# A recommendation model's kernel: both top layers from fp32r splits over 128 samples to plain fp32 over 32 samples in four column tiles

## The chip, the cores and the metric

One NeuronCore of a Trainium2 chip runs the kernel. The metric is the device time of one execution in microseconds. A core has five engines that are used here: TensorE (PE, its weight loads PEld), VectorE (DVE), ScalarE (ACT), GpSimd (POOL) and SyncE (SP), and DMA queues that SP and POOL fill.

## The reference

A model of DLRM form for 512 samples. Three small dense layers turn 13 numbers of a sample into a vector x of 128. From 26 tables of 12500 rows one row of 128 is fetched for each sample. All pairs of the 27 vectors give 351 dot products; they and x go through two layers of 1024 and one of 1.

```python
x = relu(dense_x @ bot_w0.T + bot_b0)      # 13 -> 512
x = relu(x @ bot_w1.T + bot_b1)            # 512 -> 256
x = relu(x @ bot_w2.T + bot_b2)            # 256 -> 128
ly = vmap(lambda W, idx: W[idx])(emb_W, lS_i)          # 26 tables
T = concatenate([x[:, None, :], transpose(ly, (1, 0, 2))], axis=1)
Z = einsum('bid,bjd->bij', T, T)
R = concatenate([x, Z[:, _LI, _LJ]], axis=1)           # 128 + 351 = 479
z = relu(R @ top_w0.T + top_b0)            # 479 -> 1024
z = relu(z @ top_w1.T + top_b1)            # 1024 -> 1024
p = sigmoid(z @ top_w2.T + top_b2)         # 1024 -> 1
```

## The kernel before

The samples are taken in four tiles k of 128, and each tile in four blocks of 32 (m runs over 16 blocks). POOL issues 104 indirect DMAs of 128 rows, 13 for a pair of blocks, that is 6.5 for a block (L286), into a buffer that holds two pairs. Every engine has its own list of instructions, written out by hand, and semaphores hold them together; so the order within an engine is the order of the code.

For each block TensorE transposes the gathered rows (`embeddings(m, h)`, L539, h = 0 with 4 of them, h = 1 with 2 or 3), ScalarE copies the first half and VectorE the second half into `vecs` (L310, L417 to L420), and TensorE makes the dot products (`gram(m)`, L550): 8 matmuls, each with 4 samples of 32 slots as 128 columns of weights and 104 moving columns, of which the 4 blocks of 26 on the diagonal are used. ScalarE and VectorE copy them to `zs` (L315, L426), two each.

For each tile the products are brought into the form the first top layer wants: 9 transposes of `zs` (`ra`, L639), copies to `feat` (L354 to L357, L473), 4 transposes of `feat` (`rb`, L645), and a split of the result into a high part `r_hi` and a low part `r_lo` in fp32r (L359, L477). `layer0` (L663) multiplies them with weights that are split in the same way: high by high, high by low and low by high, 9 matmuls of 512 columns for each half n of the 1024 outputs. The part of that layer that comes from x has been made earlier in plain fp32 (`first_layer_x`, L558) and is added by VectorE (L493). `transposes_h0` (L604) and two splits (L363, L498) prepare the second layer, `layer1` (L617): 24 matmuls of 512 columns for each half. VectorE adds the bias, takes the relu and the dot product with the last weights (`dot`, L485, L487). The end is a transpose of the sums (L710), the sigmoid (L383) and the DMA of the output.

The second half of `layer1` of tile k - 1 is held back and cut into pieces that stand between the steps of tile k (`HELD`, `HELD_AT`, `fill`); the first half is cut up between the embeddings and grams of the next tile (`back`). Weights of the top layers come in 22 pieces through a ring of 8 buffers, `stage`; ScalarE makes the high part (L305) and VectorE the low part (L412) of each.

A plain fp32 matmul shows in the trace as two pairs of weight load and matmul, one behind the other; this text calls such a pair a pass. A matmul in fp32r and a transpose are one pass.

Of the kernel before, what the change touches and what calls it, by code (L numbers as in the profile page):

```python
# [5 lines left out]
F32 = mybir.dt.float32  # L21
F32R = mybir.dt.float32r
I32 = mybir.dt.int32
# [3 lines left out]
P = 128  # L27
B = 512
TILES = B // P
# [3 lines left out]
SLOTS = 32  # L33
NF = 1 + TABLES
S = P // SLOTS
G = P // S
PB = 4
BLOCKS = 4
GB = G // BLOCKS
SB = GB * S  # L40
PAIRS = 2 * TILES
FULL = TABLES // PB
REST = TABLES - FULL * PB
GP = 2 * FULL + 1
NZ = S * TABLES
# [3 lines left out]
OFF = [sum(COUNT[:k]) for k in range(FK + 1)]  # L49
KZ = OFF[FK]  # L50
H = 1024
HC = H // P
N = 512
NH = H // N
# [8 lines left out]
STAGES = 8  # L63

PIECES = [(c, n) for n in range(NH) for c in range(FC)] + [(FC + c, n) for n in range(NH) for c in range(HC)]


def program(nc, idx, bot_first, bot_biases, bot_rest, top_w0x_t, top_w0z_t, top_b0, top_w1_t, top_b1, top_w2, top_b2, emb, out):
    with ExitStack() as ctx:
# [3 lines left out]
        def bank(name):  # L73
            return ctx.enter_context(nc.psum_tensor(name, [P, N], F32))
# [4 lines left out]

        idx_raw = sb("idx_raw", [P, TILES * TABLES], I32)  # L80
        idx_neg = sb("idx_neg", [P, TILES * TABLES], I32)
        idx_all = sb("idx_all", [P, TILES * TABLES], I32)
        idx_base = sb("idx_base", [P, TILES * TABLES], I32)
        ident = sb("ident", [P, P])
        bot_a = sb("bot_a", [DENSE, B + BOT0])
# [5 lines left out]
        bw2 = bot_c[:, C0 * BOT1:].rearrange("p (c n) -> p c n", n=D)  # L91
        w0x = sb("w0x", [P, H])
        b1_all = sb("b1_all", [P, H])
        b1_parts = sb("b1_parts", [P, N], F32R)
        ones_f = sb("ones_f", [P, P])
        ones = sb("ones", [P, P], F32R)
        w2_row = sb("w2_row", [P, H])
        b2_col = sb("b2_col", [P, 1])
        stage = sb("stage", [P, STAGES, N])
        w_hi = sb("w_hi", [P, FC + HC, H], F32R)  # L100
        w_lo = sb("w_lo", [P, FC + HC, H], F32R)

        rows = sb("rows", [P, 2 * GP, D])
        vecs = sb("vecs", [P, G, S, SLOTS])
        x_t = sb("x_t", [P, B])
        xpart = sb("xpart", [P, TILES, H])
        zs = sb("zs", [P, NF, G])
        feat = sb("feat", [FC * G, S, KZ])
        r_hi = sb("r_hi", [KZ, FC, S, G], F32R)
        r_lo = sb("r_lo", [KZ, FC, S, G], F32R)  # L110
        h0 = sb("h0", [P, H])
        h0_hi = sb("h0_hi", [P, HC, P], F32R)
        h0_lo = sb("h0_lo", [P, HC, P], F32R)
        dots = sb("dots", [P, NH, TILES])
        probs = sb("probs", [TILES, P])

        bx0 = xpart[:, 0:2, :].rearrange("p a (b n) -> p (a b) n", n=B)
        bx1 = xpart[:, 2:3, :].rearrange("p a (b n) -> p (a b) n", n=B)
        b0_row = h0
        h1 = h0  # L120

        em = [bank(f"em{i}") for i in range(2)]
        zp = ctx.enter_context(nc.psum_tensor("zp", [P, 2, N], F32))
        zz = [zp[:, i, :] for i in range(2)]
        xx = [bank(f"xx{i}") for i in range(2)]
        mm = [bank(f"mm{i}") for i in range(2)]

# [6 lines left out]
        last_in = sem("last_in")  # L134
        stage_in = [sem(f"stage_in{i}") for i in range(STAGES)]
        row_in = [sem(f"row_in{i}") for i in range(2 * GP)]
        out_done = sem("out_done")

        const_step = sem("const_step")
        consts = sem("consts")  # L140
        base_set = sem("base_set")
        base_scaled = sem("base_scaled")

        bot_mm = sem("bot_mm")
        xp_mm = sem("xp_mm")
# [5 lines left out]
        h0_mm = sem("h0_mm")  # L151
# [4 lines left out]
        w_hi_done = sem("w_hi_done")  # L156
        b1_hi_done = sem("b1_hi_done")
# [3 lines left out]
        r_hi_done = sem("r_hi_done")  # L161
        h0_hi_done = sem("h0_hi_done")
# [3 lines left out]
        ones_set = sem("ones_set")  # L166
        zeroed = sem("zeroed")
        bot_dve = sem("bot_dve")
        w_lo_done = sem("w_lo_done")
        b1_lo_done = sem("b1_lo_done")  # L170
        em_dve = sem("em_dve")
        z_dve = sem("z_dve")
        ra_dve = sem("ra_dve")
        r_lo_done = sem("r_lo_done")
        h0_done = sem("h0_done")
        h0_lo_done = sem("h0_lo_done")
        mm_read = sem("mm_read")
        dots_done = sem("dots_done")


        def cols_of(m, h):
            own = [m % 2 * FULL + i for i in (range(PB) if h == 0 else range(PB, FULL))]
            return own + [2 * FULL] if h == 1 and m % 2 == 0 else own

        def slot(m, i):
            return m // 2 % 2 * GP + i

        def vecs_of(m, first, count):
            g = m % BLOCKS * GB
            return vecs[:, g:g + GB, :, first:first + count].rearrange("p g s t -> p (g s) t")  # L190

        def em_src(h):
            n = PB if h == 0 else FULL - PB
            return em[h][:, 0:n * P].rearrange("p (t q) -> p q t", q=SB)

        def em_dst(m, h):
            return vecs_of(m, 1, PB * PB) if h == 0 else vecs_of(m, 1 + PB * PB, PB * (FULL - PB))

        def shared_src():
            a = (FULL - PB) * P  # L200
            return em[1][:, a:a + P].rearrange("p (t q) -> p q t", t=REST)

        def shared_dst(m):
            g = m % BLOCKS * GB
            return vecs[:, g:g + 2 * GB, :, 1 + FULL * PB:NF].rearrange("p g s t -> p (g s) t")

        def x_src(m):
            k, g = m // BLOCKS, m % BLOCKS * GB
            return x_t[:, k * P:(k + 1) * P].rearrange("p (s g) -> p g s", g=G)[:, g:g + 2 * GB, :]

        def x_dst(m):
            g = m % BLOCKS * GB
            return vecs[:, g:g + 2 * GB, :, 0]


        ra_banks = (*zz, xx[0])
        rb_bank = xx[1]

        def xp_bank(i, n):
            return (xx, mm)[i % 2][n]  # L220


        def z_src(s):
            q = slice(s * SLOTS, (s + 1) * SLOTS)
            return zp[q, :, 0:PB * NZ].rearrange("p b (g s f) -> p s b g f", s=S, f=TABLES)[:, s]

        def z_dst(m, s):
            q, g = slice(s * SLOTS, (s + 1) * SLOTS), m % BLOCKS * GB
            return zs[q, 1:NF, g:g + GB].rearrange("p f (b g) -> p b g f", g=PB)


        def ra_bank(k):
            return ra_banks[k // PB][0:FC * G, (k % PB) * P:(k % PB + 1) * P]

        def ra_src(k):
            return ra_bank(k).rearrange("p (s q) -> p s q", q=SLOTS)[:, :, 0:COUNT[k]]

        def rb_src():
            return rb_bank[0:KZ, 0:S * FC * G].rearrange("p (s c g) -> p c s g", c=FC, g=G)
# [3 lines left out]
        @block.sync  # L243
        def _(sp):
            sp.dma_start(idx_raw[:, :], idx).then_inc(idx_in, 16)
            sp.dma_start(bot_a[:, :], bot_first).then_inc(bot0_in, 16)
            sp.dma_start(bot_c[:, :], bot_rest).then_inc(bot2_in, 16)
            sp.dma_start(bot_b[:, :], bot_biases).then_inc(bot1_in, 16)
            sp.dma_start(w0x[:, :], top_w0x_t).then_inc(w0x_in, 16)
            sp.dma_start(b0_row[:, :], top_b0.partition_broadcast(P)).then_inc(w0x_in, 16)  # L250
            for i, (c, n) in enumerate(PIECES):
                if i >= STAGES:
                    sp.wait_ge(w_lo_done, i - STAGES + 1)
                cols = slice(n * N, (n + 1) * N)
                if c < FC:
                    sp.dma_start(stage[0:KZ, i % STAGES, :], top_w0z_t[c, :, cols]).then_inc(stage_in[i % STAGES], 16)
                else:
                    sp.dma_start(stage[:, i % STAGES, :], top_w1_t[(c - FC) * P:(c - FC + 1) * P, cols])\
                        .then_inc(stage_in[i % STAGES], 16)
                if i == 13:  # L260
                    sp.dma_start(b1_all[:, :], top_b1.partition_broadcast(P)).then_inc(last_in, 16)
                    sp.dma_start(w2_row[:, :], top_w2.partition_broadcast(P)).then_inc(last_in, 16)
                    sp.dma_start(b2_col[:, :], top_b2.partition_broadcast(P)).then_inc(last_in, 16)
            sp.wait_ge(probs_done, 1)
            sp.dma_start(out.rearrange("(t p) o -> t (p o)", p=P), probs[:, :]).then_inc(out_done, 16)
            sp.wait_ge(out_done, 16)
# [494 lines left out]
```

## Time and profile before

| | us |
|---|---|
| median of 3 runs | 168.62 (168.05 to 169.98) |
| the profiled execution's own time | 167.89 |
| its span, first to last instruction | 165.8 |
| PE busy | 148.1 (89%), 757 passes |
| POOL busy | 103.6 (63%) |
| DVE, ACT busy | 76.5, 55.2 |

The own time is 2.1 us over the span, and the median is 0.7 us over the own time. Busy time of TensorE is the union of its modelled matmul spans, so what a pass costs in a dense stretch is read from the time that a run of passes takes, not from the mean length of one.

### The profile page before, as it was taken

The numbers are of one execution on the slowest core, as the hardware profiler recorded it, in microseconds if no ns is written. First come the engines' busy times: TensorE is split into PE (matmuls) and PEld (weight loads), VectorE is DVE, ScalarE is ACT, GpSimd is POOL, SyncE is SP. The second block draws the span as 40 slices with busy tenths as digits, with TensorE's granted clock in tenths as the row PEclk, the third lists the DMA queues.
The fourth block names the chain that finished last, engine by engine and source line by source line (L and its number), as shares of the span: only waits on it lengthen the run. The fifth ranks groups of instructions, "written<-read, shape, count | busy, mean of one in ns | idle before, by whom it ended". The sixth has DMA issues, their size and how long they took to land.

```text
span 165.8 us, 2093 instructions
## 1 busy us (share of the span) xinstructions
PE 148.1 (89%) x757; PEld 112.1 (68%) x757; DVE 76.5 (46%) x173; ACT 55.2 (33%) x111; POOL 103.6 (63%) x118
## 2 busy tenths in 40 slices
PE   2999989885667899998999999899999989999994
PEld 1433345564666678887978889697879968777781
DVE  3315664978834333434348343434734353463311
ACT  3115783833432402440451244044124304312300
POOL 6777777777777777777777777777777770000000
PEclk9999999998765569999999999999999999999999
DMA  4799999852122222221222222222112220000000
GB/s 121 292 279 255 340 362 368 273 178 58 48 47 51 61 47 51 53 56 48 47 63 48 51 51 59 47 56 58 46 49 51 60 50 16 0 0 4 0 0 0
DMA packets 7667, 15.55 MB, mean 94 GB/s; under 512 B 2533, under 2 KB 2537, under 8 KB 7658
## 3 DMA queue, kind: packets, MB, share of 16 engines
q0 software_dynamic: 3328, 6.82, 16.7%
q1 hardware_dynamic: 4330, 8.61, 15.8%
q8 instruction: 6, 0.10, 0.2%
q14 instruction: 3, 0.02, 0.0%
HBM read 15.42 MB, written 0.00 MB: 93 GB/s over the span
## 4 chain that ended last, share of the span: by engine, by line
PE 73%; DMA 10%; DVE 10%; issue 2%; ACT 2%; SPq 2%; DVEq 0%
PE mm L617 26%; PE zp L550 19%; PE mm L663 11%; PE em L539 6%; DMA stage<-in_top_w0z_t 6%; DVE zs L426 4%; DMA stage<-in_top_w_t 4%; DVE w_lo L412 3%; PE zp L639 3%; PE xx L604 2%; PE mm L558 2%; PE xx L645 1%; PE xx L558 1%; ACT w_hi L305 1%; DVE vecs L417 1%
## 5 line engine op out<-in xcount | busy, mean ns | idle before, releaser
L286 POOL DMA_INDIRECT rows<-in_emb,idx_all x104 | 101.2, 973 | 31.9 <-issue 31.1
L550 PE MATMUL zp<-vecs 128*128 128x104 f32 x256 | 34.6, 293 | 8.4 <-DVE zs L426 3.4
L550 PEld LDWEIGHTS zp<-vecs 128*128 128x128 f32 x256 | 33.4, 208 | 10.8 <-issue 5.5
L315 ACT ACTIVATE zs<-zp 32x208 f32<-32x208 f32 x32 | 17.1, 533 | 41.9 <-PE zp L550 41.7
L426 DVE COPY zs<-zp 32x208 f32<-32x208 f32 x32 | 17.0, 530 | 30.3 <-PE zp L550 30.0
L617 PE MATMUL mm<-w_hi,h_lo 128*128 128x512 f32 x64 | 19.6, 413 | 0.0
L617 PE MATMUL mm<-w_hi,h_hi 128*128 128x512 f32 x64 | 19.6, 413 | 0.0
L617 PE MATMUL mm<-w_lo,h_hi 128*128 128x512 f32 x64 | 19.5, 412 | 0.0
L412 DVE TENSOR_TENSOR w_lo<-stage,w_hi 128x512 fp32r<-128x512 f32 (+1 forms) x22 | 14.6, 693 | 7.0 <-ACT w_hi L305 6.8
L539 PEld LDWEIGHTS em<-ident,rows 128*128 128x128 f32 x104 | 13.7, 149 | 6.0 <-issue 3.6
L539 PE MATMUL em<-ident,rows 128*128 128x128 f32 x104 | 16.8, 281 | 0.0
L305 ACT ACTIVATE w_hi<-stage 128x512 fp32r<-128x512 f32 (+1 forms) x22 | 13.2, 625 | 9.7 <-DMA stage<-in_top_w0z_t 8.0
L310 ACT ACTIVATE vecs<-em 128x512 f32<-128x512 f32 x16 | 10.1, 633 | 13.1 <-PE em L539 13.0
L617 PEld LDWEIGHTS mm<-w_hi,h_hi 128*128 128x128 f32 x64 | 11.0, 189 | 2.8 <-issue 1.0
L617 PEld LDWEIGHTS mm<-w_lo,h_hi 128*128 128x128 f32 x64 | 11.2, 189 | 1.8
L363 ACT ACTIVATE h_hi<-xx 128x512 fp32r<-128x512 f32 x8 | 4.8, 598 | 22.7 <-PE xx L604 22.7
L617 PEld LDWEIGHTS mm<-w_hi,h_lo 128*128 128x128 f32 x64 | 11.1, 189 | 1.7
L493 DVE TENSOR_TENSOR h<-mm,xpart 128x512 f32<-128x512 f32 x8 | 5.5, 692 | 11.1 <-PE mm L663 11.1
L571 PE MATMUL zp<-xpart,bot_c 128*128 128x512 f32 x16 | 10.1, 797 | 0.0
L417 DVE COPY vecs<-em 128x256 f32<-128x256 f32 x16 | 6.8, 423 | 6.8 <-PE em L539 5.2
L498 DVE SCALAR_TENSOR_TENSOR h_lo<-xx,h_hi 128x512 fp32r<-128x512 f32 x8 | 5.5, 685 | 8.3 <-ACT h_hi L363 8.3
L571 PEld LDWEIGHTS zp<-xpart,bot_c 128*128 128x128 f32 x16 | 3.9, 256 | 7.0 <-issue 5.0
(71 smaller groups left out, 132.0 us busy)
## 6 DMA issues: line engine op xcount, KB each, us to landing
stage<-in_top_w_t SPq DMA_DIRECT2D x16, 256.0 KB, 9.9
rows<-in_emb,idx_all POOLq DMA_INDIRECT x104, 2.7
stage<-in_top_w0z_t SPq DMA_DIRECT2D x6, 252.0 KB
bot_c<-in_bot_rest SPq DMA_DIRECT2D x1, 640.0 KB
w0x<-in_top_w0x_t SPq DMA_DIRECT2D x1, 512.0 KB, 4.6
h<-in_top_b SPq DMA_DIRECT2D x1, 512.0 KB, 7.1
b_all<-in_top_b SPq DMA_DIRECT2D x1, 512.0 KB, 6.6
w_row<-in_top_w SPq DMA_DIRECT2D x1, 512.0 KB, 6.8
```

Of the source, the lines that this page charges most:

```text
L286: nc.gpsimd.indirect_dma_start(rows[:, at, :], None, emb, bass.IndirectOffsetOnAxis(idx_all[:, c:c + 1], 0)).then_inc(row_in[at], 16)
L305: nc.scalar.activation(w_hi[0:kp, c, n * N:(n + 1) * N], stage[0:kp, i % STAGES, :], ACT.Copy)\
L310: nc.scalar.activation(em_dst(m, 0), em_src(0), ACT.Copy).then_inc(em_act, 1)
L315: last = nc.scalar.activation(z_dst(m, s), z_src(s), ACT.Copy)
L412: nc.vector.tensor_tensor(w_lo[0:kp, c, cols], stage[0:kp, i % STAGES, :], w_hi[0:kp, c, cols].bitcast(F32), ALU.subtract).then_inc(w_lo_d ...
L417: last = nc.vector.tensor_copy(em_dst(m, 1), em_src(1))
L426: last = nc.vector.tensor_copy(z_dst(m, s), z_src(s))
L539: last = nc.tensor.transpose(em[h][:, j * P:(j + 1) * P], rows[:, slot(m, i), :], ident[:, :])
L550: last = nc.tensor.matmul(zz[g // PB][:, g % PB * NZ:(g % PB + 1) * NZ], v, v[:, :, 1:NF], start=True, stop=True)
L571: last = nc.tensor.matmul(zz[m][:, :], bw1[:, c, m * P:(m + 1) * P], bx0[:, c, :], start=(c == 0), stop=(c == C0 - 1))
L617: last = nc.tensor.matmul(mm[n][:, :], (h0_hi if part == "hi" else h0_lo)[:, c, :], (w_hi if w_part == "hi" else w_lo)[:, FC + c, cols], s ...
L663: last = nc.tensor.matmul(mm[n][:, :], (r_hi, r_hi, r_lo)[a][:, c, :, :], (w_hi, w_lo, w_hi)[a][0:KZ, c, cols], start=(i == 0), stop=(i == ...
```

## The change

All work goes in 16 blocks m of 32 samples, and all products are plain fp32. Wherever the result has 32 rows or fewer for one set of weights, it is made in a 32-column tile of the array, with its output in 32 partitions of a PSUM bank, and four such matmuls with different tiles follow one another in the code: the four quarters of 1024 outputs (`layer1`, first layer), four groups of 8 samples (gram), four groups of features (`ra`). Splits of weights and activations, `stage` and its ring, `xpart` and the late bias matmul are gone; the weights lie in SBUF whole, all rows of the gathers have buffers of their own, and the bias of the first layer is a row of `w0z`. `layer1` of block m - 1 is cut into 8 chunks that stand between the steps of block m (`HELD`).

The parts of the diff stand in the order SP, POOL, ScalarE, VectorE, TensorE; `high(m)` is ScalarE's copy of 256 columns from `ht` to `h0_t`. Per block TensorE gets, in passes: `embeddings` 6.5 (full array), gram 64 (32 columns of weights, 26 moving), x part of the first layer 8 (256 moving), `ra` 18, `rb` 4 transposes (full array), first layer 24 (256 moving), `h0` 2 transposes (full array), `layer1` 64 (256 moving).

```diff
-L1_STEPS = [(a, w, c) for h in range(2) for a, w in (("hi", "hi"), ("hi", "lo"), ("lo", "hi"))
-            for c in range(PB * h, PB * (h + 1))]
-HELD = 10
-HELD_AT = {"em": 14, "z": 18, "ra": 21, "rb": len(L1_STEPS)}
+Q = 32
+S = P // Q
+BLOCKS = B // Q
+GB = Q // S
+BUFS = 4
+RA_GROUPS = ((8, 1), (7, 2), (6, 3), (5, 4, 0))
+M = FC * GB
+NJ = H // S
+NI = NJ // P
+W1_DMAS = 4
+KCS = [(i, j) for i in range(NI) for j in range(S)]
+HELD = (2, 4, 5, 6, 7, 8)
...
+            sp.dma_start(w0z.rearrange("p c n -> p (c n)"), top_w0z_t).then_inc(w0z_in, 16)
+            n = HC // W1_DMAS
+            for i in range(W1_DMAS):
+                sp.dma_start(w1[:, i * n:(i + 1) * n, :].rearrange("p c n -> p (c n)"), top_w1_t[:, i * n * H:(i + 1) * n * H])\
+                    .then_inc(w1_in[i], 16)
...
+            for m in range(BLOCKS):
+                for h in range(2):
+                    for c in cols_of(m, h):
+                        nc.gpsimd.indirect_dma_start(rows[:, c, :], None, emb,
+                                                     bass.IndirectOffsetOnAxis(idx_all[:, c:c + 1], 0))\
+                            .then_inc(row_in[2 * m + h], 16)
...
+            for m in range(BLOCKS):
+                if m > 0:
                     embeddings(m)
+                act.wait_ge(z_mm, m + 1)
...
+                nc.scalar.activation(zs[:, 1:NF, :].rearrange("p f g -> p g f"),
+                                     zb[:, 0:GB * TABLES].rearrange("p (g f) -> p g f", f=TABLES), ACT.Copy).then_inc(z_act, 1)
+                act.wait_ge(ra_mm, m + 1)
...
+                nc.scalar.activation(feat_of(0), ra_out(0), ACT.Copy)
+                nc.scalar.activation(feat_of(1), ra_out(1), ACT.Copy).then_inc(ra_act, 1)
+                act.wait_ge(l0_mm, m + 1)
...
+                nc.scalar.activation(h0[:, :], l0[:, 0:NJ], ACT.Relu).then_inc(h0_act, 1)
+                high(m)
...
+            for m in range(BLOCKS):
                 dve.wait_ge(em_mm, 2 * m + 2)
...
                 last = nc.vector.tensor_copy(em_dst(m, 1), em_src(1))
                 if m % 2 == 0:
                     nc.vector.tensor_copy(shared_dst(m), shared_src())
+                    last = nc.vector.tensor_copy(vecs[:, samples(m, 2), 0], x_t[:, m * Q:(m + 2) * Q])
                 last.then_inc(em_dve, 1)
...
+                nc.vector.tensor_copy(feat_of(2), ra_out(2))
+                nc.vector.tensor_copy(feat_of(3), ra_out(3)).then_inc(ra_dve, 1)
+                dve.wait_ge(rb_mm, m + 1)
...
+                nc.vector.tensor_copy(r[0:KZ, :, :, :], rb[0:KZ, 0:S * M].rearrange("p (s c g) -> p c s g", s=S, c=FC))\
+                    .then_inc(r_dve, 1)
+                if m > 0:
+                    dot(m - 1)
+            dot(BLOCKS - 1)
...
+            def layer1(m, first, end):
...
+                for at in range(first, end):
+                    i, j = KCS[at]
+                    c = j * NI + i
+                    if at == 0:
+                        pe.wait_ge(ht_act, m + 1)
+                        if m > 0:
+                            pe.wait_ge(l1_read, m)
...
+                    for n in range(S):
+                        last = nc.tensor.matmul(l1[n * Q:(n + 1) * Q, 0:NJ], h0_t[:, i, j, :],
+                                                w1[:, c, n * NJ:(n + 1) * NJ], start=(at == 0), stop=(at == HC - 1))
...
+            for m in range(BLOCKS):
+                layer1(m - 1, 0, HELD[0])
                 embeddings(m, 1)
+                layer1(m - 1, HELD[0], HELD[1])
+                pe.wait_ge(em_act, m + 1)
+                pe.wait_ge(em_dve, m + 1)
...
+                for g in range(GB):
+                    for s in range(S):
+                        v = vecs[:, m % BUFS * Q + s * GB + g, :]
+                        last = nc.tensor.matmul(zb[s * Q:(s + 1) * Q, g * TABLES:(g + 1) * TABLES], v, v[:, 1:NF],
+                                                start=True, stop=True)
+                last.then_inc(z_mm, 1)
+                layer1(m - 1, HELD[1], HELD[2])
...
+                for j in range(S):
+                    nc.tensor.matmul(l0[j * Q:(j + 1) * Q, 0:NJ], x_t[:, m * Q:(m + 1) * Q],
+                                     w0x[:, j * NJ:(j + 1) * NJ], start=True, stop=False)
                 pe.wait_ge(z_act, m + 1)
...
+                for t in range(max(map(len, RA_GROUPS))):
+                    for a, ks in enumerate(RA_GROUPS):
+                        if t < len(ks):
+                            k = ks[t]
+                            last = nc.tensor.matmul(ra_out(a)[:, :, INSIDE[k]:INSIDE[k] + COUNT[k]],
+                                                    zs[:, FC * k:FC * (k + 1), :], ident_s[:, :, 0:COUNT[k]],
+                                                    start=True, stop=True)
+                last.then_inc(ra_mm, 1)
+                layer1(m - 1, HELD[2], HELD[3])
+                pe.wait_ge(ra_act, m + 1)
+                pe.wait_ge(ra_dve, m + 1)
...
+                    last = nc.tensor.transpose(rb[0:KZ, s * M:(s + 1) * M], feat[:, s, :], ident[0:M, 0:M])
                 last.then_inc(rb_mm, 1)
+                layer1(m - 1, HELD[3], HELD[4])
...
+                pe.wait_ge(r_dve, m + 1)
+                for c in range(FC):
+                    k = KZ + 1 if c == 0 else KZ
+                    for j in range(S):
+                        last = nc.tensor.matmul(l0[j * Q:(j + 1) * Q, 0:NJ], r[0:k, c, :, :],
+                                                w0z[0:k, c, j * NJ:(j + 1) * NJ], start=False, stop=(c == FC - 1))
+                last.then_inc(l0_mm, 1)
+                layer1(m - 1, HELD[4], HELD[5])
+                pe.wait_ge(h0_act, m + 1)
...
+                for i in range(NI):
+                    last = nc.tensor.transpose(ht[:, i * P:(i + 1) * P], h0[:, i * P:(i + 1) * P], ident[:, :])
+                last.then_inc(ht_mm, 1)
+                if m < BLOCKS - 1:
                     embeddings(m + 1, 0)
+            layer1(BLOCKS - 1, 0, HC)
+            pe.wait_ge(fold_step, 2)
+            pe.wait_ge(dots_done, BLOCKS)
+            nc.tensor.matmul(zb[0:BLOCKS, 0:Q], dots[:, :], fold[:, :], start=True, stop=True).then_inc(lt_mm, 1)
```

## Rows read from the trace of the kernel before

**Rows 1.** The page's slices of the span, 4.1 us each, in tenths

```profile
PE   2999989885667899998999999899999989999994
POOL 6777777777777777777777777777777770000000
PEclk9999999998765569999999999999999999999999
```

**Rows 2.** Windows of the span: length, busy us per engine (instructions), granted clock, DMA share

```profile
3.20:10.30 7.10, 7.07 (x8) 2.49 (x8) 2.25 (x5) 0.69 (x1) 5.18 (x6) 1.00 0.84 303
...
37.00:56.00 19.00, 12.35 (x59) 10.91 (x58) 9.99 (x22) 6.89 (x17) 14.43 (x16) 0.67 0.21 54
...
81.00:110.10 29.10, 28.11 (x178) 23.76 (x178) 13.27 (x33) 9.05 (x20) 22.01 (x23) 1.00 0.22 53
...
139.40:165.80 26.40, 23.58 (x120) 18.06 (x118) 8.45 (x21) 4.96 (x12) 0.00 (x0) 1.00 0.00 1
```

**Rows 3.** The gathers' line and tile: durations ns min/median/max, first and last start

```profile
L286 POOL DMA_INDIRECT rows<-in_emb,idx_all x104: 940/944/1396, 4.0 to 135.6; - x104
...
L539 PE MATMUL em<-ident,rows x104: 270/272/421, 21.9 to 138.5; 128*128 128x128 f32 x104
...
DMA to landing us min/median/max: 2.5/2.7/8.0
```

**Rows 4.** The chain that ended last: start, length, what, instructions merged

```profile
23.54 0.58 ACT x_t L319
...
35.86 1.74 PE mm L558 x4
...
71.53 1.77 PE zp L550 x16
...
79.62 0.66 PE em L539 x6
...
156.97 5.64 PE mm L617 x24
```

**Rows 5.** Groups of the whole span, shapes apart: busy, mean ns of one

```profile
L550 PEld LDWEIGHTS zp<-vecs 128*128 128x128 f32 x256 | 33.4, 208 | 10.8 <-issue 5.5 <-ACT vecs L310 4.8
...
L315 ACT ACTIVATE zs<-zp 32x208 f32<-32x208 f32 x32 | 17.1, 533 | 41.9 <-PE zp L550 41.7
...
L417 DVE COPY vecs<-em 128x256 f32<-128x256 f32 x16 | 6.8, 423 | 6.8 <-PE em L539 5.2 <-ACT x_t L319 1.3
...
L363 ACT ACTIVATE h_hi<-xx 128x512 fp32r<-128x512 f32 x8 | 4.8, 598 | 22.7 <-PE xx L604 22.7
...
L477 DVE TENSOR_TENSOR r_lo<-xx,r_hi 126x128 fp32r<-126x128 f32 x12 | 2.7, 284 | 6.9 <-ACT r_hi L359 6.9
...
L419 DVE COPY vecs<-em 128x128 f32<-128x128 f32 x8 | 2.2, 281 | 0.0
L420 DVE COPY vecs<-x_t 128x64 f32<-128x64 f32 x8 | 1.9, 234 | 0.0
...
L357 ACT ACTIVATE feat<-xx 96x104 f32<-96x104 f32 x4 | 1.1, 275 | 0.0
```

**Rows 6.** Timeline of the end: start, length, engine, instruction, wait before it

```profile
142.73 0.83 PEld L639 LDWEIGHTS zp<-ident,zs 128*96 128x96 f32 x8 [0.70 <-ACT zs L315]
...
163.38 0.09 PEld L710 LDWEIGHTS zp<-ident,dots 128*4 128x4 f32 x2 [0.77 <-DVE h L487]
163.38 0.38 PE L710 MATMUL zp<-ident,dots 128*4 128x128 f32 x2 [0.48 <-DVE h L487]
163.80 0.36 ACT L383 ACTIVATE probs<-zp,b_col 4x128 f32<-4x128 f32 x1 [8.88 <-PE zp L710]
```

**Rows 7.** The page's DMA issues: count, KB each, us to landing

```profile
stage<-in_top_w_t SPq DMA_DIRECT2D x16, 256.0 KB, 9.9
...
stage<-in_top_w0z_t SPq DMA_DIRECT2D x6, 252.0 KB
```

**Rows 8.** Waits of SP's queue: us in total, times, longest

```profile
SPq L258 <- DVE w_lo L412: 17.7, 11, 5.4
```

More of the change, by code:

```diff
@@ L126, in program @@
-        mm = [bank(f"mm{i}") for i in range(2)]
+        w0z = sb("w0z", [KZ + 1, FC, H])
+        w1 = sb("w1", [P, HC, H])
+        rest = sb("rest", [P, 2 * NJ + 1])
+        b1_row, w2_row, b2_col = rest[:, 0:NJ], rest[:, NJ:2 * NJ], rest[:, 2 * NJ:2 * NJ + 1]
+        rows = sb("rows", [P, PAIRS * GP, D])
+        vecs = sb("vecs", [P, BUFS * Q, Q])
+        zs = sb("zs", [P, NF, GB])
+        feat = sb("feat", [M, S, KZ])
+        r = sb("r", [KZ + 1, FC, S, GB])
+        h0 = sb("h0", [P, NJ])
@@ L185, in slot, with samples @@
[L185 to L190, printed above, removed]
+            pair, b = divmod(m, 2)
+            first = pair * GP + b * FULL
+            own = list(range(first, first + H0G) if h == 0 else range(first + H0G, first + FULL))
+            return own + [pair * GP + 2 * FULL] if h == 1 and b == 0 else own
+        def samples(m, n=1):
+            return slice(m % BUFS * Q, (m % BUFS + n) * Q)
@@ L308, in embeddings @@
             def embeddings(m):
                 act.wait_ge(em_mm, 2 * m + 1)
+                if m == 0:
+                    act.wait_ge(cleared, 1)
+                if m >= BUFS:
+                    act.wait_ge(z_mm, m - BUFS + 1)
                 nc.scalar.activation(em_dst(m, 0), em_src(0), ACT.Copy).then_inc(em_act, 1)
-            def gram(m):
-                act.wait_ge(z_mm, m + 1)
-                for s in range(S // 2):
-                    last = nc.scalar.activation(z_dst(m, s), z_src(s), ACT.Copy)
-                last.then_inc(z_act, 1)
@@ L576, in _ @@
                 pe.wait_ge((bot_act, bot_dve)[c], 3)
[L577 removed]
+                last = nc.tensor.matmul(zb[:, :], bw2[:, c, :], bx1[:, c, :], start=(c == 0), stop=(c == C1 - 1))
                 if c == 0:
@@ L598, in _ @@
-            pe.wait_ge(mm_read, NH * (TILES - 1))
-            def transposes_h0(k, h):
-                pe.wait_ge(h0_done, 2 * k + h + 1)
-                for c in range(PB):
-                    q = PB * h + c
-                    last = nc.tensor.transpose(xx[h][:, c * P:(c + 1) * P], h0[:, q * P:(q + 1) * P], ident[:, :])
-                last.then_inc(h0_mm, 1)
-            def layer1(k, n, first, end, bias=False):
-                cols = slice(n * N, (n + 1) * N)
-                for i in range(first, end):
-                    part, w_part, c = L1_STEPS[i]
-                    if i == 0 and bias:
-                        pe.wait_ge(b1_lo_done, 1)
-                        nc.tensor.matmul(mm[n][:, :], ones[:, :], b1_parts[:, :], start=True, stop=False)
-                    if n == 0 and w_part == "hi" and c % PB == 0:
-                        pe.wait_ge(h0_hi_done if part == "hi" else h0_lo_done, 2 * k + c // PB + 1)
-                    last = nc.tensor.matmul(mm[n][:, :], (h0_hi if part == "hi" else h0_lo)[:, c, :],
-                                            (w_hi if w_part == "hi" else w_lo)[:, FC + c, cols],
-                                            start=(i == 0 and not bias), stop=(i == len(L1_STEPS) - 1))
-                if end == len(L1_STEPS):
-                    last.then_inc(l1_mm, 1)
@@ L704, in _ @@
-            for k in range(TILES):
-                front(k)
-                back(k)
-            for n in range(NH):
-                pe.wait_ge(dots_done, NH * (TILES - 1) + n + 1)
-                last = nc.tensor.matmul(zz[0][0:TILES, 0:P], dots[:, n, :], ident[:, :],
-                                        start=(n == 0), stop=(n == NH - 1))
-            last.then_inc(lt_mm, 1)
+                layer1(m - 1, HELD[3], HELD[4])
+                if m == 0:
+                    pe.wait_ge(w0z_in, 16)
```

609 lines of the change are left out of this document (170 added, 439 removed).

## The prediction

> **What bounds the kernel now.** I read the slices first: TensorE is at eight tenths or more nearly everywhere, and POOL stops at slice 33 of 40 [rows 1]. So two things run side by side, and the windows say which sets the end. In the steady part TensorE is busy 28.1 of 29.1 us for one tile of 128 samples [rows 2], that is 7.3 us per block of 32. The gathers run at their own pace from 4.0 to 135.6 us, 131.6 / 103 = 1.28 us each, 8.3 us per block, and land 2.7 us after issue, the last at 138.3; the last transpose of gathered rows starts at 138.5 [rows 3]. So TensorE, which starts late, has caught up with the gathers at the very end, and what follows, 26.4 us with POOL idle and TensorE busy 23.6 [rows 2], is the rest of the last 128 samples: their second layer alone is 48 passes. A kernel with 32 samples in flight could shorten that tail to one block's. It is only worth having if TensorE still keeps up: it must do a block in about 8.4 us (below). The sum is therefore TensorE's time per block, times fifteen.
>
> **Prices of passes.** A plain fp32 pass of 512 columns costs 1.74 / 4 = 0.435 us, an fp32r pass of 512 columns 5.64 / 24 = 0.235, a gram pass (128 weight columns, 104 moving) 1.77 / 16 = 0.111, a transpose 0.66 / 6 = 0.110 [rows 4]. Moving columns alone would make a gram pass 104 / 512 x 0.435 = 0.088, so there the weight load of 128 columns is the price, and a load of 32 columns would be a quarter, 0.028.
>
> **The change, part by part, per block.** Streams of 256 columns cost 0.217 a pass when alone. Before, layer 1 takes 192 passes x 0.235 = 45 us in all; after, 16 x 64 x 0.217 = 222 us if the tiles run one after the other and 55.6 if four run at once. So fp32 in four tiles is at best a bit dearer than the splits; all depends on how many streams run abreast, and no row of before shows two matmuls in different column tiles. The bounds are a factor of 1 and of 4. I take 4: a pass's weight load and its matmul start together with the next load right behind [rows 6], so starting an instruction takes little, and the four outputs share nothing. This is the step I am least sure of.
> - `layer1` 64 x 0.217 / 4 = 3.48; first layer, products part, 24 passes: 1.30; x part, 8 passes: 0.43. Together 5.21 (alone: 20.8).
> - gram, 64 passes: loads one after the other 64 x 0.028 = 1.8. Ends: 0.45 if four loads overlap too, 7.1 if a pass costs 0.111 whatever its size. I take 1.8, since the row shows the load as what counts.
> - `ra`, 18 passes with 1008 moving columns in all: 0.86 in a row, 0.21 four abreast, 2.0 at 0.111 a pass. I take 0.5.
> - full-array transposes: `embeddings` 6.5 x 0.110 = 0.72, `rb` 4 x 0.110 = 0.44, `h0` 0.22.
> - Work: 5.21 + 1.8 + 0.5 + 0.72 + 0.44 + 0.22 = 8.9 us.
>
> **Waits.** Now each block, not each tile, runs the whole chain gram, `zs`, `ra`, `feat`, `rb`, `r`, first layer, `h0`, `ht`. A hand-over costs about 0.2 from the start of the last short pass to ACT or DVE beyond the 0.11 it streams, and 0.13 back (for the first, the load of L710 starts at 163.38 and ScalarE at 163.80) [rows 6]; I use 0.34 for both. The copies, from [rows 5]: `zs` 0.53, two of `feat` 0.55, `r` 0.28, `h0` 0.38 and `h0_t` 0.38 (between 0.275 for 104 columns and 0.598 for 512), VectorE's embeddings 0.42, in even blocks 0.42 + 0.28 + 0.23, mean 0.67. What covers them is a chunk of `layer1`, 0.43 each:
> - `zs` 0.87 against a chunk and the x part, 0.87: 0.
> - `feat` 0.89 against one chunk: 0.45. `r` 0.62 against one: 0.2. `h0` 0.72 against one: 0.3.
> - `h0_t` 0.72 against the transposes of `embeddings(m + 1, 0)`, 0.44: 0.3. Embeddings 1.0 against two chunks: 0.15.
> Sum 1.4, so 10.3 us per block. If the cover is gone (block 0), these waits are 2.7 us. Behind a waiting TensorE the next chunks queue, and ACT and DVE wait for them; neither is near full, with some 2.4 us of copies a block each.
>
> **Changes of shape.** Between column tiles and full array the code switches six times a block, three of them not beside a wait. The tail of a pass beyond its columns is 0.38 - 0.11 - 0.11 = 0.16 us [rows 6]; so the bound is 0 to 3 x 0.16 = 0.5 us per block, 7 us in all. I take 0, as the pieces of the chain follow one another without a gap where shapes of weights change [rows 4]. The Trainium skill, page TensorEngine Tiling (Array Packing), section Key Properties, says that a change of the tiling mode, unlike a change of the tile, drains the engine; by it the forecast would be some 7 us later. No row of before tests it.
>
> **What goes or moves at no cost.** The splits of weights (L305, L412) were beside TensorE after the start; SP's 17.7 us of waits for the ring [rows 8] go. The weights are 5.7 MB either way: before, about eight pieces of 0.25 MB in flight landed 9.9 us after issue [rows 7], 0.2 MB/us, which would have all of `w1` in at about 35 us, and block 0's first chunk wants it at 33. I put this at 0, bound 0 to 4 us once. POOL issues the same 104 gathers without waits; they hardly waited before. DVE and ACT lose splits, add a few waits for buffers that are long free.
>
> **The sum.** The start is that of before: `x_t` is done at 24.1 [rows 4], since TensorE sets the bottom layers; with VectorE's copy of x, gram(0) begins at 24.6. Block 0: work 1.8 + 0.43 + 0.5 + 0.44 + 1.30 + 0.22 = 4.7, waits 2.7, and 0.44 for the next embeddings: 32.4. Fifteen blocks of 10.3: 186.9. The last `layer1` without neighbours: wait 0.7 + 3.5, less the 0.44 that has no successor: 190.7. From the last matmul to the end of the span it is 3.6, as the last DVE operation, L710, the sigmoid and the output DMA took before: 194.3. With the 2.1 outside the span 196.4; the median stood 0.7 above the profiled execution: **197 us**. Within four abreast, gram and `ra` at their low ends and waits halved give a block of 7.7 to 8.4; with drains and less than four abreast in effect 11 to 12, so 160 to 222. Two rows say that the start can cost more: TensorE's granted clock fell to 5 and 6 tenths where it waited much [rows 1], 0.67 over 37 to 56 us with 12.4 of 19 us busy [rows 2]; block 0 waits a third of its time, up to 5 us. The Trainium skill, TensorE: Matmul & The Clock Gate, Part 3, measured 3.07 times for four tiles abreast and not 4; by that estimate 5.21 would be 6.8 and the time 25 us later, at 222.
>
> **Rivals.**
> 1. *The gathers bound it, and the tail shrinks (faster).* The kernel is equal to before at 32.4 + 15 P + 7.4 = 165.8, P = 8.4 us per block; below that it wins. Place: the gram and the waits. If gram's loads overlap (0.45), `ra` is 0.21, `rb` half, and the waits halve, P is 7.7 and the end is where the last gather at 138.3 plus one block's chain (embeddings 1.3, 7.4, 0.7 + 3.5 + 3.6) puts it, 155: 158 us. For it: the column streams alone are only 5.2. Against: 190 passes instead of 47 per 32 samples. Chance 0.14.
> 2. *Only two abreast.* An fp32 matmul is two passes in the same tile, one behind the other in the code; if matmuls start strictly in order, the second waits for the first, and only then may the next tile's first start. Then a second pass overlaps with the next tile's first, never more. [rows 6] show the two passes of L710 in 0.38 us, in turn. Streams 10.4 per block, most waits covered (0.45 left): P = 14.5, and 33.7 + 218 + 0.7 + 7.0 + 3.6 - 0.4 = 263, so 266 us. The same page of the Trainium skill says in Part 3 that matmuls keep program order in start and end and only weight loads are pulled ahead, which speaks for this rival. Chance 0.25.
> 3. *It does not do what it says: tiles in turn, a fixed price per pass, or the low clock.* In turn: P = 24.5, 425 us. At 0.11 a pass for any size, 190 passes make 21 us, some 365. The 13-row matmuls at 3.2 to 10.3 us took 7.07 / 8 = 0.88 a pass, twice 0.435, which is 1.2 against 2.4 GHz though the row's granted clock reads 1.00 [rows 2]; the array is narrow here too, and four abreast at half clock gives about 16 us a block, 290. Chance 0.11.
>
> **How the numbers follow.** The forecast's case, four abreast with a block of 8.5 to 12 us, has 0.50, own range 168 to 222. Cases 1 to 3 have 0.14, 0.25 and 0.11. The range takes in the fast case from its middle on and the second: 159 to 272, which leaves case 3 and the edges, 0.2. Within 1% (what a measurement of this kernel can tell from no change) needs P inside 0.2 us: 0.03. Faster 0.14, slower 0.83.
>
> **What would show it.** Four abreast: 64 passes of `layer1` alone at the end in about 3.5 us (7 for two, 14 for one). Gram: 64 passes in about 1.8 us. The period of the blocks by the starts of gram: 10.3. TensorE waiting for `feat` about 0.45 a block, and POOL done at the same 136.5 with TensorE some five blocks behind it. Wrong it would be if the transposes of block 15 start within 2 us after the last landing (case 1), or if gram takes over 4 us (a price per pass).

## The result, and the profile of the changed kernel

| | before | changed |
|---|---|---|
| median, us | 168.34 (167.26 to 169.98, 4 runs) | 239.42 (238.47 to 239.93, 4 runs) |
| ratio | | 1.425, 95% interval 1.415 to 1.434 |
| span of the profiled execution | 165.8 | 236.6 |

Slower, as forecast, and inside the range (159 to 272), but by 71 us where 28 were forecast. The slices of the changed kernel (engines and clock in tenths) show something that the sum does not have:

```profile
PE   4998100000000047699999999999999999999992
...
POOL 6777777777777777777777500000000000000000
PEclk9999755555555555589999999999999999999998
DMA  6322227943632222222222100000000000000000
GB/s 197 96 78 75 74 77 238 317 146 94 225 107 69 78 76 76 64 55 60 48 58 59 45 4 6 0 3 6 3 3 3 3 3 3 3 3 3 4 3 0
```

A slice is now 5.9 us. TensorE does nothing for nine of them, while the DMA engines never stop: they move 77 and 78 GB/s in the first and the last of the nine, and up to 317 between, where `w1` comes in. The waits name the cause (us in total, times, longest):

```profile
PE l L445 <- DMA w0z<-in_top_w0z_t: 59.8, 1, 59.8
...
PEld l L366 <- DMA w<-in_top_w_t: 5.9, 3, 2.9
```

L445 is the first layer's products part. The page's DMA issues have the transfer, one of 1.5 MB. The four of `w1` behind it take 56.5 us from issue to landing, where the pieces of before took 9.9 [rows 7].

```profile
w<-in_top_w_t SPq DMA_DIRECT2D x4, 1024.0 KB, 56.5
...
w0z<-in_top_w0z_t SPq DMA_DIRECT2D x1, 1524.0 KB
```

The windows (length, busy us per engine, granted clock, DMA share, GB/s) show the wait, and behind it a stretch in which TensorE works at half the clock, 0.50, with more waits for `w1`:

```profile
25.90:85.60 59.70, 0.01 (x1) 0.00 (x0) 0.26 (x1) 0.00 (x0) 45.07 (x49) 0.51 0.45 142
85.60:100.00 14.40, 10.09 (x132) 4.51 (x136) 0.43 (x1) 1.40 (x3) 11.03 (x12) 0.50 0.27 75
```

So the 24 passes of the first layer take 2.83 us there, where they take 1.34 further on:

```profile
85.68 2.83 PE l L445 x24
```

POOL's gathers start at 4.0 us as before; the last starts at 132.9, where it was 135.6 [rows 3]. After the hole the chain of the changed kernel is regular; here is one block and the start of the next (start, length, what, instructions merged):

```profile
126.85 0.75 PE zb L403 x48
127.60 0.48 PE l L366 x8
128.08 0.43 PE l L413 x8
129.51 0.39 PE rb L435 x4
129.90 0.57 PE l L366 x8
130.47 1.34 PE l L445 x24
131.84 0.39 ACT h L265
132.28 0.44 PE ht L454 x2
132.72 0.44 PE em L350 x4
133.19 1.07 PE l L366 x16
134.63 1.00 PE l L366 x16
135.63 0.52 PE zb L403 x43
```

Here 24 passes of 256 columns take 1.34 us, 0.056 each, where one alone would take 0.217 by [rows 4]: nearly four run abreast, 3.9. Gram's 64 passes are done in 0.75 to 0.8 us (some of them merge into the next row, whose 8 passes take 0.48 where 8 take 0.43 elsewhere). From gram to gram it is 8.8 us (135.63 - 126.85), not the 10.3 of the sum.

### The profile page after: what moved, and what is told of

Its sections match the earlier page's. It is cut to its first block, busy times and chain, and to the rows that moved or that the text cites. A ratio compares the mean times of both kernels' runs of the same rounds, so it can differ in the third digit from the quotient of the medians.

```text
span 236.6 us, 6804 instructions
## 1 busy us (share of the span) xinstructions
PE 156.1 (66%) x3078; PEld 85.0 (36%) x3078; DVE 40.7 (17%) x140; ACT 45.4 (19%) x103; POOL 101.0 (43%) x118
## 4 chain that ended last, share of the span: by engine, by line
PE 61%; another core or an unknown queue 27%; ACT 5%; issue 4%; DMA 1%; DVE 1%; SPq 0%; ACTq 0%; DVEq 0%
PE l L366 23%; PE l L445 10%; PE em L350 6%; PE zb L403 4%; PE ht L454 3%; PE l L413 3%; PE rb L435 3%; ACT h L265 3%; PE ht L379 2%; PE ra L424 2%; ACT feat L261 2%; PE l L379 1%; DMA bot_a<-in_bot_first 1%; PE zb L373 1%
## 5 line engine op out<-in xcount | busy, mean ns | idle before, releaser
L366 PE MATMUL l<-w,h_t 128*32 128x256 f32 x1024 | 77.4, 394 | 4.7 <-DMA w<-in_top_w_t 3.7
L445 PE MATMUL l<-w0z,r 126*32 126x256 f32 (+1 forms) x384 | 25.0, 395 | 59.8 <-DMA w0z<-in_top_w0z_t 59.8
L445 PEld LDWEIGHTS l<-w0z,r 126*32 126x32 f32 (+1 forms) x384 | 11.3, 112 | 70.0 <-DMA w0z<-in_top_w0z_t 59.9
L366 PEld LDWEIGHTS l<-w,h_t 128*32 128x32 f32 x1024 | 27.2, 111 | 22.2 <-DMA w<-in_top_w_t 5.9
L255 ACT ACTIVATE zs<-zb 128x208 f32<-128x208 f32 x16 | 8.9, 555 | 46.3 <-PE zb L403 46.3
L403 PEld LDWEIGHTS zb<-vecs 128*32 128x32 f32 x1024 | 12.3, 113 | 5.6 <-issue 4.0
L403 PE MATMUL zb<-vecs 128*32 128x26 f32 x1024 | 13.1, 196 | 0.9 <-issue 0.9
L413 PE MATMUL l<-w0x,x_t 128*32 128x256 f32 x128 | 10.8, 396 | 0.0
L454 PE MATMUL ht<-ident,h 128*128 128x128 f32 x32 | 7.3, 310 | 1.6 <-ACT h L265 0.5
L424 PE MATMUL ra<-ident,zs 128*24 128x104 f32 (+8 forms) x288 | 7.7, 218 | 0.5 <-ACT zs L255 0.5
## 6 DMA issues: line engine op xcount, KB each, us to landing
w<-in_top_w_t SPq DMA_DIRECT2D x4, 1024.0 KB, 56.5
```

What stands on the lines that cost most here:

```text
L255: nc.scalar.activation(zs[:, 1:NF, :].rearrange("p f g -> p g f"), zb[:, 0:GB * TABLES].rearrange("p (g f) -> p g f", f=TABLES), ACT.Copy) ...
L366: last = nc.tensor.matmul(l1[n * Q:(n + 1) * Q, 0:NJ], h0_t[:, i, j, :], w1[:, c, n * NJ:(n + 1) * NJ], start=(at == 0), stop=(at == HC - 1))
L403: last = nc.tensor.matmul(zb[s * Q:(s + 1) * Q, g * TABLES:(g + 1) * TABLES], v, v[:, 1:NF], start=True, stop=True)
L413: nc.tensor.matmul(l0[j * Q:(j + 1) * Q, 0:NJ], x_t[:, m * Q:(m + 1) * Q], w0x[:, j * NJ:(j + 1) * NJ], start=True, stop=False)
L424: last = nc.tensor.matmul(ra_out(a)[:, :, INSIDE[k]:INSIDE[k] + COUNT[k]], zs[:, FC * k:FC * (k + 1), :], ident_s[:, :, 0:COUNT[k]], start ...
L445: last = nc.tensor.matmul(l0[j * Q:(j + 1) * Q, 0:NJ], r[0:k, c, :, :], w0z[0:k, c, j * NJ:(j + 1) * NJ], start=False, stop=(c == FC - 1))
```

## The experiments

### Why `w0z` comes 60 us late

What sets this transfer apart is its row count: `w0z` has 126 rows of weights and one for the bias, 127. The first run gives it 128 rows, the last one of zeros that no matmul reads.

```diff
-        w0z = sb("w0z", [KZ + 1, FC, H])
+        w0z = sb("w0z", [P, FC, H])
-    w0z = np.zeros((KZ + 1, FC, H), w0.dtype)
+    w0z = np.zeros((P, FC, H), w0.dtype)
-        "top_w0z_t": w0z.reshape(KZ + 1, FC * H),
+        "top_w0z_t": w0z.reshape(P, FC * H),
```

> The weights w0z padded from 127 to 128 rows with a row of zeros that no matmul reads; all else as in the changed kernel. Theory A (a transfer of 127 rows is not shared out over the 16 DMA engines, so that it goes row by row): 128 rows are shared out, the 59.8 us wait before the first layer goes to under 2 us, the low clock behind it too, and the time is 22.3 + 7.4 for block 0 + 15 x 8.76 + 9 + 2.8, about 173 us. Rival B (the transfer is slow because it is one large one of 1.5 MB with rows of 12 KB): the wait stays at 55 to 60 us and the time at 239.

172.23 us, 1.020 times before (1.012 to 1.028), so about 2% slower. With one row more the transfer takes 9.1 us from issue to landing, no wait on it is left, and the clock keeps its 9:

```profile
PEclk9999999999999999999999999999999999999998
DMA  4999982212212222223122222232222200000000
GB/s 117 384 372 401 392 310 58 56 47 61 54 51 60 52 52 61 53 52 64 46 56 59 51 57 55 50 65 47 50 66 49 57 10 4 4 0 6 4 0 0
...
w0z<-in_top_w0z_t SPq DMA_DIRECT2D x1, 1536.0 KB, 9.1
```

The first layer of block 0 now starts at 26.65, 59 us earlier:

```profile
26.65 1.54 PE l L445 x24
```

Next, 127 rows in three transfers with rows of 4 KB:

```diff
-            sp.dma_start(w0z.rearrange("p c n -> p (c n)"), top_w0z_t).then_inc(w0z_in, 16)
+            for c in range(FC):
+                sp.dma_start(w0z[:, c, :], top_w0z_t[:, c * H:(c + 1) * H]).then_inc(w0z_in, 16)
```

> Still 127 rows, but in three transfers of 4 KB a row (one for each c). Theory A: the row count decides, three times one engine, the same 1.5 MB by one engine, a wait of 50 to 65 us and a time of 230 to 245 us (unless the three fall on different engines: then a third of it, some 200 us). Rival B: smaller rows and transfers are fast, the wait goes to under 5 us, 173 us.

237.11 us in one run; the wait stays:

```profile
PEld l L446 <- DMA w0z<-in_top_w0z_t: 56.6, 1, 56.6
```

So neither the size of a transfer nor the length of its rows is the cause, and cutting it in three gives no more speed. Then 126 rows and 1:

```diff
+            sp.dma_start(w0z[0:KZ].rearrange("p c n -> p (c n)"), top_w0z_t[0:KZ, :]).then_inc(w0z_in, 16)
+            sp.dma_start(w0z[KZ:KZ + 1].rearrange("p c n -> p (c n)"), top_w0z_t[KZ:KZ + 1, :]).then_inc(w0z_in, 16)
```

> 126 rows and the last row as a transfer of its own. Theory A in its form 'an even division over up to 16 engines': 126 = 14 x 9, so 14 engines, the wait under 3 us, 173 us. Theory A in its form 'all multiples of 16 and nothing else': still one engine, wait 55 to 60 us, 239 us. Rival B: as the changed kernel, 239 us.

176.81 us in one run, and no wait on `w0z`. So the row count need not be a multiple of 16; 126 is also the height of the pieces of before [rows 7]. The run is 4.6 us above e1, and 4.0 of it lie in block 0, where the granted clock fell (0.71 from 22 to 31 us, and 24 passes of the first layer took 2.82 us where e1 has 1.54). Last, the 127 rows at the end of SP's queue:

> The transfer of 127 rows is issued after those of w1 and of the last biases. Theory A: w1 is in before block 0 is through and the waits on it (3.7 us) go, but w0z takes its 64 us all the same, from about 20 us, so first layer at 80 to 90 us and a time of 230 to 240 us. Rival C (w0z is only starved by w1, which shares the queue, and would be fast alone): w0z lands some 5 us after w1, at 35 to 45 us, and the time is 185 to 195 us.

237.54 us in one run, and the wait is longer though every other transfer is in:

```profile
PE l L445 <- DMA w0z<-in_top_w0z_t: 65.6, 1, 65.6
```

It had nothing to compete with but the gathers, which move 50 to 60 GB/s. The DMA packets in the trace show how it went: the 127 rows of 12 KB start one behind the other, 0.56 us apart and 0.5 us long each, from 20.0 to 90.5 us, and that is 22 GB/s. The 128 rows of e1 all start between 6.2 and 11.1 us, many at once; in the changed kernel the 127 take from 6.8 to 84.4. The order of the queue is not the cause, but a slow transfer ahead of `w1` delays `w1` too: 56.5 us to landing in the changed kernel, 15.5 in e1, 11.5 here. The Trainium skill, page DMA: Bandwidth & Descriptors, in the section on why a DMA increments its semaphore by 16, says that the number of engines of such a DMA is the largest one up to 16 that divides its outer dimension, and gives 127 partitions as a case for one engine; the four runs agree (128, 126 and 1, three times 127, 127 last), and so do the packets, one row at a time.

### What four tiles abreast are worth

Both runs start from e1. In turn: the tile is the outer loop, and each step of four matmuls has one tile (block 0 also waits for all of `w1`).

```diff
-                for at in range(first, end):
-                    i, j = KCS[at]
-                    c = j * NI + i
+                for step in range(first, end):
...
+                    n = step // 2
+                    for at in range(step % 2 * 4, step % 2 * 4 + 4):
+                        i, j = KCS[at]
+                        c = j * NI + i
```

> With w0z in 128 rows (e1_rows128, 172.2 us). The same 32 matmuls of the second layer per block, but the tile is the outer loop: each step between other work has the same column tile four times, so that nothing can run beside it. Theory A (the speed comes from four streams abreast): the 64 passes cost 0.217 each, 13.9 us for 3.5, 10.4 more per block less some 0.9 of waits that are then covered, 315 to 340 us, and 13.9 us for the last layer alone. Rival B (the engine finds free tiles by itself, the order in the code does not matter): 172 us.

323.39 us in one run. In pairs, `for at, n in [(2 * (step % 4) + a, 2 * (step // 4) + b) for a in range(2) for b in range(2)]`:

> With w0z in 128 rows (172.2 us). The second layer with two tiles in alternation in each step, the other two tiles in the second half. Theory A: two abreast, the last layer alone takes 7 us, 3.5 more per block less some 0.7 of covered waits, 215 to 228 us. The order rival of the prediction (the two passes of one matmul stand behind one another, only a second and the next first overlap, so four in the code gave no more than two) would give 172 here, as two tiles would then be as good as four.

217.22 us in one run. So it is 172, 217 and 323 us for four, two and one. The last layer stands alone at the end of the chain, here in e1, e6 and e5, each in a fence of its own:

```profile
161.25 3.71 PE l L366 x64
```

```profile
204.34 6.30 PE l L367 x64
```

```profile
305.31 11.52 PE l L368 x64
```

3.71 was forecast as 3.5. The 11.52 is less than 64 x 0.217 = 13.9, and windows of e5 over that stretch show why (length, PE busy (passes)):

```profile
305.30:307.90 2.60, 2.59 (x12) 1.00 0.00 0
307.90:308.80 0.90, 0.90 (x9) 1.00 0.00 0
308.80:310.50 1.70, 1.70 (x10) 1.00 0.00 0
```

12 of the first tile's 16 passes come 0.216 us apart; then 9 start in 0.9 us, twice the rate, while that tile still has 4 to go; then it is single file again. So the next tile's passes must start ahead of passes that stand before them in the code. In the chain of e5 it can be seen by line, where a chunk of 8 passes of `layer1` (L368, one tile) is followed in the code by the first layer (L447, all tiles):

```profile
300.79 0.04 PE l L447 x3
300.83 0.17 PE l L368
301.01 0.04 PE l L447 x3
301.05 0.17 PE l L368
```

Three passes of L447 start before each of the last passes of L368. That would explain why the two passes of a plain fp32 matmul, both in one tile, don't halve the concurrency: passes of the other tiles behind them need not wait. The Trainium skill, TensorE: Matmul & The Clock Gate, Part 3, has matmuls in program order in start and end; for passes of different column tiles these rows show otherwise.

### Gram

```diff
-                for g in range(GB):
-                    for s in range(S):
+                for s in range(S):
+                    for g in range(GB):
```

> With w0z in 128 rows (172.2 us). The 32 gram matmuls of a block with the same tile eight times in a row in place of the four tiles in turn. Theory A (gram is so cheap, 0.75 to 0.9 us for 64 passes and not 1.8, because the loads and streams of the four tiles overlap): in turn a pass costs 0.025 to 0.05, gram takes 1.6 to 3.2 us, and the time is 185 to 205 us. Rival B (a pass costs what it costs, some 13 ns, wherever its tile is): 172 us.

190.59 us in one run; in its chain a gram with 61 passes merged takes

```profile
74.04 1.60 PE zb L403 x61
```

and with the rest some 1.7 to 1.8: 0.028 a pass, just the price that the forecast had from the load of 32 weight columns. It holds for passes that follow one another in one tile. With the tiles in turn the loads overlap too, and 64 passes cost 0.75 to 0.8, 0.012 each.

### Changes between column tiles and full array

In the chain 16 passes of `layer1` between transposes take 1.07 and 1.00 us, where 16 at 0.217 / 4 would take 0.87. Two runs ask whether the change of shape is the price. First, two changes fewer per block:

```diff
-                embeddings(m, 1)
+                if m == 0:
+                    embeddings(0, 1)
...
                     embeddings(m + 1, 0)
+                    embeddings(m + 1, 1)
```

> With w0z in 128 rows (172.2 us). embeddings(m + 1, 1) stands right behind embeddings(m + 1, 0) at the end of block m in place of amid the second layer, so two changes between column tiles and full array fall away per block. Theory A (each such change costs about 0.15 us, as 16 passes between them take 1.07 and 1.00 us for 0.87, and three transposes 0.48 for 0.33): 0.3 less per block, and the wait for the copy of h0_t, 0.2 to 0.3, is covered by the longer run of transposes; 8.76 goes to 8.2 to 8.4, the end to 164 to 167 us. Rival B (the extra time belongs to the passes, not to the change of shape): 0 to 0.3 less, 168 to 172 us.

170.16 us (1.007 to 1.015 times before): 2 us gained where 5 to 8 were expected. By its time alone the run would speak for rival B (168 to 172). The chains tell more. From the start of `ht` to gram, with 7 transposes of `embeddings` between, e1 takes 3.46 us (72.64 to 76.10) and e8 3.06 (107.02 to 110.08); with 6 it is 3.35 and 2.96. So two changes fewer gave 0.4 us, 0.2 each. But 0.3 of it was lost between gram and `ra`: ScalarE's copy of the products, `zs`, starts 0.83 us after gram in e1 (gram in the first fence, the copy at 76.93) and 1.14 after it in e8 (second fence).

```profile
76.10 0.75 PE zb L403 x48
```

```profile
101.29 0.44 PE zb L404 x39
102.43 0.56 ACT zs L255
```

Why gram is done later there was not tried. Then two changes more per block: `embeddings(m, 0, 2, 3)` is the third transpose alone, `embeddings(m, 0, 3, 4)` the fourth.

```diff
-                layer1(m - 1, 0, HELD[0])
-                embeddings(m, 1)
+                layer1(m - 1, 0, 1)
+                if m > 0:
+                    embeddings(m, 0, 2, 3)
+                layer1(m - 1, 1, 2)
+                if m > 0:
+                    embeddings(m, 0, 3, 4)
+                embeddings(m, 1)
...
-                    embeddings(m + 1, 0)
+                    embeddings(m + 1, 0, 0, 2)
```

> e1_rows128 (172.2 us) with the same transposes, but of the four of embeddings(m, 0) the third stands after the first chunk of the second layer and the fourth after the second, so there are two more changes between column tiles and full array per block and nothing else is added. Theory (0.15 us a change): 0.3 more per block, 175 to 178 us. Rival (changes of shape cost nothing): 171 to 173 us.

180.76 us, 8.5 more than e1, where 3 to 6 were expected. Here is the stretch before gram in a block with 6 transposes of `embeddings`, of e1 (first fence) and of e10 (second fence):

```profile
82.44 1.07 PE l L366 x16
83.51 0.37 PE em L350 x2
83.88 1.00 PE l L366 x16
```

```profile
86.80 0.64 PE l L368 x8
87.44 0.26 PE em L351
87.70 0.57 PE l L368 x8
88.27 0.48 PE em L351 x3
88.75 1.00 PE l L368 x16
```

Each run of one shape takes 0.13 to 0.21 us more than its passes: 8 passes 0.64 and 0.57 for 0.43, one transpose 0.26 for 0.11, three 0.48 for 0.33. From the first row to gram it is 2.44 us in e1 and 2.95 in e10, and 0.51 more per block is 7.6 of the 8.5 us. The expectation said that nothing else is added, but something is. In both kernels the first row starts 0.91 us after `ht` (81.53 and 85.89), since `layer1` waits there for ScalarE's copy of `ht`. In e1 four transposes, 0.44 us, fill that wait, in e10 only two. So of the 0.51 the two transposes that were moved out of the wait are 0.22, and the two changes 0.29, 0.15 each, just as expected. The rest of the 8.5 lies behind gram: `zs` starts 1.24 us after it in every other block (98.93 to 100.17) and 0.61 in the others (89.75 to 90.36), 0.1 more on average than the 0.83 of e1. Why was not tried.

So a change costs 0.15 (e10) to 0.2 us (e8). That it costs something is what the Trainium skill says in kind: TensorEngine Tiling (Array Packing), Key Properties, has a change of the tiling mode drain the engine.

### A version that beats both

This is e8 with two edits: the chunks of `layer1` are moved to where TensorE still waited, and ScalarE's wait for `rest` (the last biases) stands amid the loop.

```diff
-HELD = (2, 4, 5, 6, 7, 8)
+HELD = (0, 2, 3, 5, 6, 8)
...
+                if m == BLOCKS // 2:
+                    act.wait_ge(rest_in, 16)
...
-            act.wait_ge(rest_in, 16)
             act.wait_ge(lt_mm, 1)
```

> e8_embeddings_together (170.2 us) with two more edits. The chunks of the second layer that stood before the gram go where TensorE still waits: HELD (2, 4, 5, 6, 7, 8) becomes (0, 2, 3, 5, 6, 8), two chunks before gram, one after it, two behind ra, one behind rb, two behind the first layer. And ScalarE's wait for the last biases stands in mid loop, so that the load of the sigmoid's table need not come after the last matmul. Theory (waits of 0.3 for feat and 0.2 to 0.3 for h0 per block are uncovered, 1.28 of table load is on the path): 0.5 less per block, 7 us, and 1.3 at the end: 160 to 163 us, below the kernel before. Rival (the waits only move, or TensorE's supply of instructions bounds the block): 167 to 170 us. The gathers' last landing at 138.3 and one block's chain allow no less than 155 in the span.

159.77 us, 0.944 times before (0.936 to 0.953). TensorE is busy 34.8 of 35 us in a window of the steady part:

```profile
101.00:136.00 35.00, 34.81 (x802) 21.86 (x795) 9.86 (x34) 10.71 (x26) 24.80 (x27) 1.00 0.24 54
```

and the table load, which came after the last matmul in e1 (first fence, from the chain), is over 3.5 us before the last matmul in e9 (second fence, ScalarE's timeline):

```profile
166.31 1.28 ACT L269
```

```profile
151.51 1.28 ACT L270 ACT_TABLE_LOAD   x1
156.57 0.28 ACT L270 ACTIVATE probs<-zb,rest 16x32 f32<-16x32 f32 x1 [3.78 <-PE zb L465]
```

That is 1.3 us of the 10.4 between e8 and e9. Most of the rest is the block: it now takes 8.1 us (the gram of block 1 starts at 31.82, that of block 15 at 145.05), for 8.7 in e8 and 8.8 in e1. The gathers come at the same pace, 8.1 us per block ((132.8 - 4.0) / 103 x 6.5), so a faster TensorE would soon wait for them; what would be left to gain, though no run shows it, is the late start and one block's tail.

## Why the prediction was wrong

Four streams abreast, the mechanism of the forecast's case, was right; one step of the sum failed outright, and several sizes in the block were off. That the sign came out as forecast is mostly luck: of the 71 us, 67 come from a transfer that the sum had at nothing, and without it the change is 2% slower (e1).

1. **The step that failed: "What goes or moves at no cost", the weights.** It had the 5.7 MB at the 0.2 MB/us of before, "bound 0 to 4 us once". The transfer of `w0z` alone took until 85.7. Of the 67.0 us between the spans of the changed kernel and e1 (236.6 and 169.6), 59.1 are the later start of the first layer (85.7 for 26.6) and 7.9 what follows: the low clock and three waits for `w1`. The sum priced bytes, and not how a transfer is laid out; the code had the number, `[KZ + 1, FC, H]`, KZ being 126. A bound from rows of pieces with 126 partitions did not hold for 127. That the time stayed in the range is no credit to the range: it was widened for a rival (two abreast, 266) that had nothing to do with it.
2. **Streams: right.** 5.21 us per block forecast; 24 passes take 1.34 (1.30), 8 take 0.43 (0.43), the last layer 3.71 (3.5). Rival 2 is refuted: it wanted 7 us for the last layer, and one tile at a time 14; only with two tiles or one in the code does it come near these (6.30 in e6, 11.52 in e5). Rival 3's low clock did not come either: 1.00 from 31 to 162 us in e1. The factor of 3.07 that the prediction takes from the Trainium skill, TensorE: Matmul & The Clock Gate, Part 3, was measured for four row tiles (K=32, N=512); the four column tiles here reach 3.9 (0.217 / 0.056), so the estimate of 222 us did not come about.
3. **Gram: 1.8 forecast, 0.75 to 0.8 measured.** The price of a load was right for one tile (e7); the sum took loads of different tiles as one behind the other. `ra` was 0.5 in the forecast and is about 0.3, probably for the same reason.
4. **Waits: 1.4 forecast, about 0.4 measured.** TensorE is busy 33.4 of 35 us from 31 to 66 us in e1, four blocks. In the chain of a block what is not TensorE's is 0.25 + 0.28 + 0.14 us before `rb` and 0.39 + 0.05 for `h0`, and of each a chunk of `layer1` (0.43) fills the most. The wait for `h0_t` was covered by the transposes. Which part of the 1.0 belongs to which wait no run separates.
5. **Changes of shape: 0 taken, 0.5 the bound.** Measured 0.15 to 0.2 each, and by the difference between the passes' prices and the chain near 0.8 over the block, so even the bound was too low: it left out the changes that stand beside a wait. The forecast read gapless pieces of the chain as free changes, but all work of before had the full array, so those rows had no change of mode in them.
6. **Together** 8.8 for 10.3 per block, 22 us over fifteen. At the end it is the other way: 4.6 us from the last layer to the end of the span in e1, where the forecast took 3.6 (the chain of before has 3.2, 162.6 to 165.8), as the load of the sigmoid's table (1.28) was not in the sum. With a whole transfer the change would have been 172, below the 197 of the forecast and 2% above before. Two errors of opposite sign, one of 67 and one of 25, left 42. TensorE in e1 is about three blocks behind POOL when the last gather is issued, not five.
7. **The clock** fell where TensorE waited, as the text feared for block 0, and its "up to 5 us" was the right size. From the start of block 0's first layer, products part, to the next gram it is 13.44 us in the changed kernel (85.68 to 99.12) and 5.35 in e1 (26.65 to 32.00); of the 8.1 more, 3.6 are the waits for `w1` and about 4.5 the clock.
8. **The fast rival** (block of 7.7 to 8.4, 158 us) exists: e9, at 8.1 a block and 159.8 us. It needed the row, the placement and the table load, none of which the change had.

## What to carry to other kernels

Look at the outermost count of every new transfer, not only at its bytes: here one row less than 128 let the rows through one at a time. With the tiles in turn a stream of plain fp32 cost about a quarter of its time, and the small products of gram also cost less than half of what they cost in one tile, since their weight loads overlap. Group what needs the full array, as each change of shape costs TensorE 0.15 to 0.2 us, but look first whether the work that you move was filling a wait. When one engine is near full, place the held-back chunks by the waits that the chain still shows: with the table load that was worth 10 us here without a new instruction.

## What the runs showed of the hardware

- A DMA with 127 rows of 12 KB moved 1.5 MB at 22 GB/s, one row at a time (71 us in e4, 78 in the changed kernel with `w1` behind it); the same with 128 rows landed in 9.1 us, waiting in the queue included.
- Eight passes of 256 columns in four column tiles take 0.43 us in the chain, as two in one tile would (2 x 0.217). The 8 weight loads of a chunk take 0.16 us and lie beside the matmuls, which are over in 0.64, as the timeline of the changed kernel shows (start, length, engine):

```profile
224.83 0.16 PEld L366 LDWEIGHTS l<-w,h_t 128*32 128x32 f32 x8
224.83 0.64 PE L366 MATMUL l<-w,h_t 128*32 128x256 f32 x8
```

- Passes of different column tiles overtake each other by a few passes (e5): 9 starts in 0.90 us after 12 in 2.59, and passes of L447 that start before passes of L368.
- A pass of 32 weight columns and 26 moving ones costs 0.028 us in one tile and 0.012 with the tiles in turn (e7, e1).
- A change between column tiles and the full array costs 0.15 to 0.2 us (e10, e8).
